# Causal mask moved from TensorE to a VectorE minimum, and a sine layer with its angles on ScalarE and its sum on TensorE

### What does this kernel compute?

```python
# first attention, per batch and head
sim = where(causal_mask, -finfo.max, q @ k.T * scale)      # 1024 x 1024
attn = softmax(sim)
adj = clip(attn + eye, 0, 1); deg = adj.sum(-1)
# then two graph layers: h = adj @ (feats @ W + b) / deg; feats = gelu(h + feats)

# feed-forward layer with the sine, width 512
hidden = x @ W1 + b1
imag = w_imag * sin(theta + hidden * 0.1)
quantum_phase = cos(theta) * w_real + sin(theta) * w_imag
act = relu(hidden + quantum_phase * imag * 0.1)
out = act @ W2 + b2
```

### What does the change do?

In the attention the mask is no longer added by two bf16 matmuls at the end of a head piece. VectorE takes the minimum of the diagonal block (128 queries of both heads) and a constant tile in place in PSUM, before it reads the diagonal; the tile holds 3e38 where a query may look and -1e38 elsewhere. The row maxima keep their mask by matmul.

In the sine layer ScalarE writes turns and angle straight from the hidden values in PSUM, with the phase and bias joined in a small vector. VectorE only rounds the turns, takes the remainder and limits it. TensorE adds the sine, multiplied by a diagonal matrix of coefficients, to the hidden values in PSUM, and ScalarE's relu reads them there and adds the bias. There are four PSUM buffers for hidden values instead of two, and four work buffers. GpSimd adds the output bias to x after the coefficients are done.

```diff
+            pool.memset(cap[:, :], 3.0e38).then_inc(pool_step, 1)
+            pool.wait_ge(pool_step, 2)
+            pool.affine_select(out=cap[:, :], in_=cap[:, :], compare_op=ALU.is_ge, fill=-1.0e38, base=0,
+                               pattern=[[1, P]], channel_multiplier=-1).then_inc(pool_step, 1)
...
-                    mm = pe.matmul(out[:, h, 0:n], part[hi(h), :], top[hi(h), at], start=False, stop=c0 > 0,
+                    mm = pe.matmul(out[:, h, 0:n], part[hi(h), :], top[hi(h), at], start=False, stop=True,
                                    skip_group_check=True)
-                if c0 == 0:
-                    for h in range(2):
-                        mm = pe.matmul(out[:, h, 0:P], mask[:, :], identb[:, :], start=False, stop=True,
-                                       skip_group_check=True)
                 mm.then_inc(score_ready, 1)
...
                 k = head_piece[jt]
                 dve.wait_ge(score_ready, u * NP + (k + 1))
+                block = pair(k % 2)[:, :, 0:P]
+                dve.tensor_tensor(block, block, cap[:, :].unsqueeze(1).broadcast_to([P, 2, P]), ALU.min).then_inc(capped, 1)
+                dve.wait_ge(capped, u * ST + (jt + 1))
                 if jt == 0:
...
+HIDS, WORKS = 4, 4
...
             pool.wait_ge(w_in, 64)
+            pool.wait_ge(coef_ready, FC)
             pool.tensor_tensor(x[:, :, :], x[:, :, :], b2[:, :].unsqueeze(1).broadcast_to([P, TT, P]),
                                ALU.add).then_inc(bias_added, 1)
...
-            def keep(n):
+            act.wait_ge(angle_ready, 2)
+
+            def angle(n):
                 g, c = items[n]
                 act.wait_ge(hid_ready, n + 1)
-                if n >= 3:
-                    act.wait_ge(act_ready, n - 2)
-                act.activation(h[:, n % 3, :], hid[n % 2][:, :], ACT.Identity, bias=vec[:, 0, c:c + 1]).then_inc(hid_kept, 1)
+                if n >= WORKS:
+                    act.wait_ge(sum_ready, n - WORKS + 1)
+                w = n % WORKS
+                act.activation(m[:, w, :], hid[n % HIDS][:, :], ACT.Identity, bias=start[:, c:c + 1],
+                               scale=0.1 * TURN).then_inc(turns_kept, 1)
+                act.activation(y[:, w, :], hid[n % HIDS][:, :], ACT.Identity, bias=phase[:, c:c + 1],
+                               scale=0.1).then_inc(angle_kept, 1)
 
             def sine(n):
                 act.wait_ge(y_ready, n + 1)
-                act.activation(y[:, n % 3, :], y[:, n % 3, :], ACT.Sin).then_inc(sine_done, 1)
+                act.activation(y[:, n % WORKS, :], y[:, n % WORKS, :], ACT.Sin).then_inc(sine_done, 1)
 
             def relu(n):
                 g, c = items[n]
-                act.wait_ge(q_ready, n + 1)
+                act.wait_ge(sum_ready, n + 1)
                 if g >= 2:
                     act.wait_ge(out_ready, g - 1)
-                act.activation(a[:, g % 2, c, :], h[:, n % 3, :], ACT.Relu).then_inc(act_ready, 1)
-
-            keep(0)
-            for n in range(len(items)):
-                if n + 1 < len(items):
-                    keep(n + 1)
+                act.activation(a[:, g % 2, c, :], hid[n % HIDS][:, :], ACT.Relu, bias=vec[:, 0, c:c + 1]).then_inc(act_ready, 1)
+
+            angle(0)
+            angle(1)
+            for n in range(N):
                 sine(n)
+                if n + 2 < N:
+                    angle(n + 2)
                 if n >= 1:
                     relu(n - 1)
-            relu(len(items) - 1)
+            relu(N - 1)
...
+            dve.wait_ge(angle_ready, 1)
+            step.then_wait(dve, dve.scalar_tensor_tensor(phase[:, :], vec[:, 0, :], 0.1, vec[:, 1, :], ALU.mult, ALU.add))
+            dve.tensor_scalar(start[:, :], phase[:, :], TURN, None, ALU.mult).then_inc(angle_ready, 1)
+
+            def reduce(n):
+                w = n % WORKS
+                k, s = m[:, w, :], y[:, w, :]
+                dve.wait_ge(turns_kept, n + 1)
+                step.then_wait(dve, dve.tensor_scalar(k, k, ROUND, ROUND, ALU.add, ALU.subtract))
+                dve.wait_ge(angle_kept, n + 1)
+                for part in TWO_PI_PARTS:
+                    step.then_wait(dve, dve.scalar_tensor_tensor(s, k, -part, s, ALU.mult, ALU.add))
+                dve.tensor_scalar(s, s, PI_IN, -PI_IN, ALU.min, ALU.max).then_inc(y_ready, 1)
+
+            reduce(0)
             dve.wait_ge(trig_ready, 2)
...
-            def angle(n):
-                g, c = items[n]
-                dve.wait_ge(hid_kept, n + 1)
-                s = y[:, n % 3, :]
-                step.then_wait(dve, dve.tensor_scalar(s, h[:, n % 3, :], 0.1, vec[:, 1, c:c + 1], ALU.mult, ALU.add))
-                turns_removed(dve, step, s, m[:, :]).then_inc(y_ready, 1)
-
-            def combine(n):
-                g, c = items[n]
-                dve.wait_ge(sine_done, n + 1)
-                dve.scalar_tensor_tensor(h[:, n % 3, :], y[:, n % 3, :], coef[:, c:c + 1], h[:, n % 3, :],
-                                         ALU.mult, ALU.add).then_inc(q_ready, 1)
+            for c in range(FC):
+                dve.tensor_scalar(diag[:, c, :], ident[:, :], coef[:, c:c + 1], None, ALU.mult).then_inc(coef_ready, 1)
...
-            for n in range(len(items)):
-                angle(n)
-                if n >= 1:
-                    combine(n - 1)
-                if n % FC == 1 and n > FC:
+            for n in range(1, N):
+                reduce(n)
+                if n % FC == 2 and n > FC:
                     add(n // FC - 1)
-            combine(len(items) - 1)
             add(3)
...
-            for n, (g, c) in enumerate(items):
-                if n >= 2:
-                    pe.wait_ge(hid_kept, n - 1)
-                pe.matmul(hid[n % 2][:, :], w1[:, c * P:(c + 1) * P], xnT[:, g * 512:(g + 1) * 512],
-                          start=True, stop=True).then_inc(hid_ready, 1)
-                if c == 1 and g >= 1:
-                    down(g - 1)
+            def hidden(n):
+                g, c = items[n]
+                if n >= HIDS:
+                    pe.wait_ge(act_ready, n - HIDS + 1)
+                pe.matmul(hid[n % HIDS][:, :], w1[:, c * P:(c + 1) * P], xnT[:, g * 512:(g + 1) * 512],
+                          start=True, stop=False, skip_group_check=True).then_inc(hid_ready, 1)
+
+            def add_sine(n):
+                g, c = items[n]
+                pe.wait_ge(sine_done, n + 1)
+                pe.wait_ge(angle_kept, n + 1)
+                if n == 0:
+                    pe.wait_ge(coef_ready, FC)
+                pe.matmul(hid[n % HIDS][:, :], diag[:, c, :], y[:, n % WORKS, :], start=False, stop=True,
+                          skip_group_check=True).then_inc(sum_ready, 1)
+
+            for n in range(3):
+                hidden(n)
+            for n in range(N):
+                add_sine(n)
+                if n + 3 < N:
+                    hidden(n + 3)
+                if n % FC == 1 and n > FC:
+                    down(n // FC - 1)
             down(3)
```

More of the change, by code:

```diff
@@ L199, in l0_attention @@
         one = sb("one", [P, 1])
+        cap = sb("cap", [P, P])
         QH = sb("QH", [P, SEQ], F32R)
@@ L241, in l0_attention @@
         score_ready, exp_done, diag_done = sem("score_ready"), sem("exp_done"), sem("diag_done")
+        capped = sem("capped")
         acc_done, s_ready, s_read, small_ready = sem("acc_done"), sem("s_ready"), sem("s_read"), sem("small_ready")
@@ L324, in _ @@
             pool.memset(one[:, :], 1.0).then_inc(pool_step, 1)
-            pool.wait_ge(pool_step, 1)
+            pool.memset(cap[:, :], 3.0e38).then_inc(pool_step, 1)
+            pool.wait_ge(pool_step, 2)
+            pool.affine_select(out=cap[:, :], in_=cap[:, :], compare_op=ALU.is_ge, fill=-1.0e38, base=0,
+                               pattern=[[1, P]], channel_multiplier=-1).then_inc(pool_step, 1)
             pool.wait_ge(const_in, NCONST)
@@ L464, in _ @@
             pe.wait_ge(cast_done, 4)
-            pe.wait_ge(pool_step, 1)
+            pe.wait_ge(pool_step, 3)
             def composite(u):
@@ L770, in _ @@
             dve.wait_ge(const_in, NCONST)
-            dve.wait_ge(pool_step, 1)
+            dve.wait_ge(pool_step, 3)
             dve.tensor_copy(mask[:, :], maskf[:, :]).then_inc(cast_done, 1)
@@ L947, in turns_removed @@
     return dve.tensor_scalar(y, y, PI_IN, -PI_IN, ALU.min, ALU.max)
+TURN = 0.15915494309189535
+HIDS, WORKS = 4, 4
 def l0_ffn(nc, d, x, xnT, ident, norm):
@@ L962, in l0_ffn @@
         coef, cosr, sinr, room = (sb(n, [P, FC]) for n in ("coef", "cosr", "sinr", "room"))
-        h, y, m = sb("h", [P, 3, 512]), sb("y", [P, 3, 512]), sb("m", [P, 512])
+        phase, start = sb("phase", [P, FC]), sb("start", [P, FC])
+        diag = sb("diag", [P, FC, P])
+        y, m = sb("y", [P, WORKS, 512]), sb("m", [P, WORKS, 512])
         a = sb("a", [P, 2, FC, 512])
-        hid = [pb(f"hid{n}", [P, 512]) for n in range(2)]
+        hid = [pb(f"hid{n}", [P, 512]) for n in range(HIDS)]
```

(6 more changed lines are left out.)

### What does the profiler show before the change?

How to read it: one execution, slowest core, us unless ns; L and a number is a source line. 1 busy time by engine, 2 the same in 40 slices (tenths; PEclk the granted TensorE clock), 3 DMA queues, 4 the chain that set the end, 5 groups by cost and what they waited for, 6 DMA issues and landing times. The chain is left out here.

```text
span 2154.2 us, 26516 instructions
## 1 busy us (share of the span) xinstructions
PE 1655.9 (77%) x9289; PEld 1028.1 (48%) x9289; DVE 1130.6 (52%) x2512; ACT 679.8 (32%) x990; POOL 784.9 (36%) x508
## 2 busy tenths in 40 slices
PE   4999999999989999999965586954219554666647
PEld 2555565665655555656653355634207311222437
DVE  5343444343444344434439823667703659999614
ACT  1333333442233333334313321321002244545212
POOL 0543435553154443455400040001052006888424
PEclk9899999999999999999996675976559766989859
DMA  1000000000000000000000000001420211212051
GB/s 49 6 1 5 5 5 5 5 1 4 6 6 1 5 5 5 5 5 0 1 11 2 6 1 6 15 12 46 137 64 18 56 32 59 79 68 78 3 155 68
DMA packets 47258, 55.97 MB, mean 26 GB/s; under 512 B 8816, under 2 KB 34696, under 8 KB 46912
## 3 DMA queue, kind: packets, MB, share of 16 engines
q1 hardware_dynamic: 44272, 49.00, 7.6%
q0 software_dynamic: 2912, 6.02, 0.8%
HBM read 42.85 MB, written 12.15 MB: 26 GB/s over the span
## 5 line engine op out<-in xcount | busy, mean ns | idle before, releaser
L348 POOL TENSOR_TENSOR l0a_acc<-l0a_E 128x1792 f32<-128x1792 f32 x16 | 64.3, 4021 | 446.1 <-ACT l0a_E L420 446.1
L813 DVE SCALAR_TENSOR_TENSOR l0a_scrap<-l0a_ring,main_ident 128x128 f32<-128x128 f32 x256 | 74.5, 291 | 269.3 <-PE l0a_ring L552 264.8
L420 ACT ACTIVATE l0a_E<-l0a_ring 128x1024 f32<-128x1024 f32 x192 | 148.8, 809 | 211.2 <-DVE l0a_scrap L813 209.9
L348 POOL TENSOR_TENSOR l0a_acc<-l0a_acc,l0a_E 128x1536 f32<-128x1536 f32 (+2 forms) x96 | 200.8, 2092 | 21.9 <-ACT l0a_E L420 14.4
L2507 PE MATMUL mx_ysum<-mx_hst,main_ident 128*128 128x512 f32 x256 | 141.4, 687 | 45.5 <-POOL mx_hst L2595 40.4
L2608 POOL TENSOR_TENSOR mx_dBu<-mx_XI,mx_BB 128x1024 f32<-128x1024 f32 x64 | 137.6, 2178 | 85.5 <-DVE mx_XI L2671 85.5
L562 PE MATMUL l0a_agg<-l0a_E,l0a_VH 128*64 128x512 f32 (+3 forms) x768 | 154.0, 509 | 0.0
L562 PE MATMUL l0a_agg<-l0a_E,l0a_F 128*64 128x512 f32 (+3 forms) x768 | 141.3, 496 | 0.0
L2580 ACT ACTIVATE mx_dA<-mx_DT,mx_A 128x512 f32<-128x512 f32 x128 | 88.1, 690 | 98.2 <-DVE mx_hst L2688 98.1
L2507 PEld LDWEIGHTS mx_ysum<-mx_hst,main_ident 128*128 128x128 f32 x256 | 53.6, 218 | 117.8 <-POOL mx_hst L2595 59.3
L165 PE MATMUL n_turned<-main_ident,n_xn 128*128 128x128 f32 x96 | 25.8, 457 | 90.8 <-DVE n_xn L135 90.8
(11 more groups left out here) (481 smaller groups left out, 3707.6 us busy)
## 6 DMA issues: line engine op xcount, KB each, us to landing
mx_BB<-mx_brows SPq DMA_DIRECT2D x32, 512.0 KB, 3.6
me_W<-in_f_w SPq DMA_DIRECT2D x16, 256.0 KB, 9.3
l0a_wp<-in_wqkv SPq DMA_DIRECT2D x16, 192.0 KB, 2.3
moe_Wg<-in_f_wg SPq DMA_DIRECT2D x8, 256.0 KB
moe_Wu<-in_f_wu SPq DMA_DIRECT2D x8, 256.0 KB
moe_Wd<-in_f_wd SPq DMA_DIRECT2D x8, 256.0 KB
moe_Y<-rt_zeros SPq DMA_DIRECT2D x2, 1024.0 KB, 11.2
e_back<-moe_Y SPq DMA_DIRECT2D x8, 256.0 KB, 4.3
```

The lines of the kernel that those rows point to most:

```text
L348: pool.tensor_tensor(dst, src, E[:, :, ecol[jt]:ecol[jt] + w], ALU.add).then_inc(acc_done, 1)
L420: act.activation(E[:, :, at:at + n], pair(k % 2)[:, :, 0:n], ACT.Exp).then_inc(exp_done, 1)
L813: dve.scalar_tensor_tensor(scrap[:, :], pair(k % 2)[:, h, 0:P], 1.0, ident[:, :], ALU.mult, ALU.mult, accum_out=eii[:, jt, h:h + 1]).then_ ...
```

### How long did it take before?

| what | value |
|---|---|
| 60 to 575 us, first eight units of the attention | PE busy 499.42 us, DVE 227.14, ACT 181.85, POOL 225.27, granted PE clock 0.96 |
| 575 to 1068 us, the other eight | PE busy 470.03 us, DVE 215.48, ACT 172.95, POOL 213.72, granted PE clock 0.97 |
| 1130 to 1235 us, with the sine layer | PE busy 53.15 us, DVE 92.99, ACT 35.84, POOL 4.50, granted PE clock 0.68 |
| DVE on the diagonal of a head, 128x128 from PSUM (L813) | 291 ns |
| DVE tensor_tensor, 128x512 from PSUM (L840) | 0.68 to 0.69 us |
| sine layer, DVE, 128x512: scale and add (L1032), turns (L943, L944), one of three remainders (L946), limits (L947), sum (L1038) | 480, 426 and 430, 692, 426, 744 ns |
| sine layer, ACT, 128x512: from PSUM (L991), sine (L995), relu (L1002) | 687, 630, 630 ns |
| sine layer, PE: two items of hidden values (L1073) | 1.96 us the first time, 3.78 us the next |
| sine layer, PE: four second products of 128x128 (L1066) | 1.05 us at the shortest, 2.08 us in most places |
| sine layer, GpSimd adds the output bias to x (L977) | starts at 1139.39 us, takes 4.50 us |

### Did it help?

The edit saved 1.6% of the run time.

The kernel after the change takes 2126.52 us (median of four runs, 2116.90 to 2135.19) against 2163.10 us of the kernel before in the same comparison; the ratio is 0.9835, with a 95% interval of 0.9811 to 0.9859. The profiled execution is the shortest of the four, with a span of 2114.9 us against 2154.2 us.

What follows compares the result with a forecast made beforehand. TensorE was taken to set the pace in the attention, VectorE in the sine layer. Savings of 27 us, 21 us in the sine items, and 2 less 1 for the diagonals make 49 us: 2115 us, range 2098 to 2136.

Steps and rivals of the forecast that it cites:

- two mask matmuls gone from TensorE: Attention, end of each head piece: 0.31 us goes, or 0.21 where a 128-row product follows; about 2.1 us per unit.
- What the minimum takes back: Attention: VectorE's minimum on 128x256 estimated at 0.42 us, each exponential some 0.15 us later against its own scores.
- the slack: Attention: TensorE comes back 0.24 us after an exponential ends, would come 0.31 earlier; some 0.3 us becomes waiting, elsewhere little.
- The attention's total: Attention: 1.7 us saved a unit, 27 us in 16 units.
- The price of a sine item: Sine layer: VectorE falls from 4.71 to 3.0 us per item, ScalarE needs 2.6, TensorE 2.85; taken as 3.35 us.
- the 21 of the sum: Sine layer: 21 us saved in 15 items at 3.35 us each, part of the 49 us.
- The fear that TensorE, with a product more per item, would stay at half the clock: Sine layer, part of the slower case: 5.6 us per item instead of 4.71, +14 us; slower had chance 0.02.
- TensorE's burst of second products: Sine layer: the burst stalls the rest a little, so 3.35 us an item is taken.
- The delayed bias addition: Sine layer: VectorE's first instruction took 4.11 us beside GpSimd's addition, which falls into the items; only 2 us gained.

### Why was the prediction near in time and wrong in the sine layer?

The forecast was 2115 us, 49 us saved; measured were 2126.52 us, 36.6 us saved, inside the range of 2098 to 2136. The main cause of the gain is the attention, where TensorE no longer adds the mask: with the attention changed alone the ratio to the kernel before was 0.9896, with the whole change 0.9835. It brought about 18 us at the full clock, and 22.3 us on average with what the clock gave, where 27 were forecast. The sine layer brought 8.6 us where about 22 were forecast, and that is the miss. These 30.9 us are what the traces show of the 36.6; the other 5.7 are assigned to nothing, and the interval of the ratio spans 30.5 to 40.9 us.

1. **The main cause of the gain: two mask matmuls gone from TensorE in each of eight head pieces per unit.** The forecast took 0.31 or 0.21 us for each, 2.1 us a unit. With the mask's matmuls gone and the minimum left out too, a unit of the attention at the full clock took 60.60 us instead of 62.69: 2.09 us. This step was exact in sum, but not in its terms. The first four head pieces gave about 0.41 us each (0.31 up to the next piece, and 0.1 more as that piece's first matmul no longer follows the mask), the fifth 0.22 us, and the last three only 0.07 or 0.08 us. That the two errors cancel is luck. With the attention changed alone the kernel took 2131.51 us, ratio 0.9896.

2. **What the minimum takes back was read too small.** The forecast gave 0.42 us for VectorE's minimum (433 ns measured), a first exponential 0.15 us later against its scores (0.26 us measured, 1.58 instead of 1.32), and 0.3 to 0.4 us of new waiting a unit. A unit with the minimum took 61.57 us, and without it 60.60, so it costs 0.97 us. The step that failed here was the slack: the forecast looked at the ninth piece of a unit, took 0.3 us there and little elsewhere. In units at the full clock the ninth piece starts 2.42 us after the eighth with the minimum and 1.97 us without it, the third 2.41 us after the second instead of 2.10, and the seventh 2.42 us after the sixth instead of 2.22: 0.45, 0.31 and 0.20 us, together the 0.97 to 0.01 us. TensorE comes back sooner while each first exponential comes later, so the slack shrank at every one of these places. Its waits for exponentials in the attention rose from 5.5 us in one place to 17.8 us in 36.

3. **The attention's total came near for two reasons, one of them the clock.** Forecast were 27 us. At the full clock the change is 1.12 us in a unit (62.69 to 61.57), about 18 us in 16. The sine layer's first matmul came at 1139.4 and 1142.7 us in two profiles with the old attention, and at 1115.1, 1115.3, 1120.5, 1121.0 and 1122.0 us in five with the new one, on average 22.3 us sooner. Nearly all of it lies in the 13 units that are neither first nor at the change of batch, 22.5 us on average. Of these, 14.6 us are 13 times 1.12 us. The other 8 go with stretches at 1.2 GHz: in these units the old attention took 15.2 and 19.0 us more in the two profiles than units at the full clock would, the new one 7.5 to 11.7 us. Without the minimum it was 21.3 us, so that such a unit took 62.24 us on average, no less than with it (62.15 to 62.47). Why the stretches are rarer or more frequent in one order of work than in another was not shown, and one profile of the kernel without the minimum, of the longest of its four runs, doesn't tell whether it is a rule there.

4. **The price of a sine item was right, even cautious.** VectorE lost three of its eight instructions on an item, and the item fell from 4.71 to 2.97 us, where 3.35 were forecast (which in 15 items makes 20.4 us and not the 21 of the sum), with a full clock for TensorE in most of the layer. At this pace VectorE is only catching up: ahead of the first burst of second products TensorE's hidden values follow each other at 3.06 us, each after a wait of 1.08 us for a relu that ScalarE runs behind the turns and angle of a later item. The fear that TensorE, with a product more per item, would stay at half the clock was not borne out: its mean granted clock was 0.69 over the layer before and 0.89 after.

5. **The order of VectorE's queue was not read; this is the step that failed most.** The forecast allowed some 0.35 us an item for TensorE's burst of second products. But the changed order has VectorE's addition of a group's product to x ahead of the next item, and TensorE begins the 3.73 us of the product only 1.6 us and 1.4 us after VectorE is through with its item in two groups, and 1.3 us before that in the third. VectorE stood 5.32, 5.16 and 2.48 us with the next item's inputs ready, 13.0 us. With that addition moved two items later, and nothing else, the layer took 68.0 us instead of 79.3, and the kernel 2111.94 us, ratio 0.9779 instead of 0.9835. Against the forecast of 66 us for the layer that leaves 2 us.

6. **The last group's product was overlooked as well.** Now all of it comes behind the last item's sine, and the last addition waits 7.08 us; in the kernel before half of the product was done by then, and it waited 3.7 us. That is 3.4 us given back at the end of the layer. Of these, 1.6 us are the clock: the product took 5.36 us at a mean granted clock of 0.68, and 3.73 us at the full clock with the bias addition left out or the addition to x moved.

7. **The delayed bias addition gained nothing, where 2 us were forecast.** GpSimd's 4.5 us held up VectorE's first instruction before (4.11 us for a 128x4 operand). Delayed, it stretched one remainder from 0.69 to 4.87 us. With the addition put back to the start the layer took 79.5 us, with it delayed 79.3 us, and without it 74.0 us (of which 1.6 us are the clock of the last product). The forecast gave no reason why half of the loss should go when the addition falls into the items; the trace has the remainder blocked until GpSimd is done (GpSimd from 1123.01 for 4.54 us, the remainders from 1123.23, the long one 4.87 us; taken as the first of the three, it ended 0.55 us after GpSimd). The Trainium skill, page "SBUF — State Buffer", section "Who interferes with whom", states that a VectorE instruction with two SBUF inputs contends with a GpSimd instruction that reads SBUF, and calls the port pair that the two engines share an exclusive lock. This trace agrees: the remainder reads turns and angle, both in SBUF, and took 4.87 us instead of 0.69 beside GpSimd.

The sum of the layer closes to 0.6 us: 66 us forecast, 13.0 for the three waits, 3.4 at the end, 2 for the bias addition, less 15 times 0.38 for the cheaper items (5.7), make 78.7 us, against 79.3 measured.

### What carries over to other kernels?

When an engine's work per item is cut, look at every instruction in its queue that waits for another engine's bulk work: a faster engine reaches it earlier, and the wait stops all that stands behind it in that engine's order. Here a move of two items was worth 11.3 us, more than the new sine layer had brought. When work moves from the engine that sets the pace to one with room, follow the delay through to the buffer that the first engine wants back: VectorE was busy for 227.14 of 515 us in this stage and had room, but the minimum lay in the chain from scores to exponential to the next scores and took back 0.97 of 2.09 us a unit. An operation that blocks another engine need not be cheaper later (79.3 us delayed, 79.5 at the start); ask what it will run beside.

### What did the runs show of the hardware?

In the attention TensorE's granted clock falls to 1.2 GHz for 3 to 4 us at a time although the engine is busy nearly all of the time. In the kernel before, each such stretch in the 13 units that lie neither first nor at the change of batch began either just behind the 1.3 us wait for the row maxima or just behind the row sums, which are matmuls of one column; here the row sums (L598) end and the next projection, 1.94 us at the full clock, takes 3.66:

```profile
337.72 1.94 PE L475 MATMUL l0a_ring<-main_xnT,l0a_wp 128*128 128x512 f32 x4
339.49 1.40 PE L598 MATMUL l0a_prod<-l0a_one,l0a_acc 128*128 128x1 f32 x12
...
341.40 1.05 PE L598 MATMUL l0a_prod<-l0a_one,l0a_acc 128*128 128x1 f32 x8
342.31 3.66 PE L475 MATMUL l0a_ring<-main_xnT,l0a_wp 128*128 128x512 f32 x4
```

The same stretch in windows of 2 us; the granted clock is the third number from the end:

```profile
340.00:342.00 2.00, 2.00 (x18) 1.60 (x18) 1.23 (x1) 0.71 (x1) 0.00 (x0) 1.00 0.00 0
342.00:344.00 2.00, 2.00 (x7) 1.13 (x7) 1.05 (x5) 0.00 (x0) 0.10 (x1) 0.58 0.00 0
344.00:346.00 2.00, 2.00 (x5) 0.44 (x5) 0.00 (x0) 0.00 (x0) 1.92 (x2) 0.57 0.00 0
```

Not every unit has one, though each has both the wait and the row sums; why was not shown. A unit of the kernel before takes 62.69 us without one, 63.05 or 64.27 us with one and 65.1 to 65.5 us with two, and five profiles of the same attention code differ by 6.9 us in when it ends. So a saving of a few us in this stage is read from units at the full clock, not from the kernel's time.
